# Layer 1's attention scores in 64-row tiles, a merged last gate/up block, smaller first loads and a new stage order, in a four-layer cross-attention kernel on eight cores

## The edit

- Self and cross scores of layer 1 use matmuls with 64 contraction rows (`half(i)`), which hold 4 heads of self attention and 8 of cross attention. The keys are copied for 4 heads instead of 8 (self, in two feature groups) and for 8 instead of 16 (cross, one copy operation instead of two). Both score banks of a tile are filled in one stage. The keys of self and cross attention no longer share a buffer. The probabilities' product with the values has one bank and one drain instead of two.
- The inner width of gate/up is padded to 704. The last chunk has three 128-column blocks (gate, a half of gate with a half of up, up) instead of four; ScalarE copies the half of up to other partitions. The last down block keeps the high part in rows 0 to 63 and the low part in rows 64 to 127, over doubled weight rows, and takes two matmuls instead of three.
- The constants come in two loads, the gate bias as one row, token types as one row and positions in 64 rows. The first matmul no longer waits for the constants.
- All streams and the banks have a new order of stages.

```diff
-GU_CHUNKS = GU_N // CHUNK
-W1_DOWN = W1_GU + NI // 2 * GU_N
+GU_LAST = 3 * GU_N // 4
+W1_DOWN = W1_GU + 2 * GU_N + GU_LAST
+GU_STARTS = [W1_GU, W1_GU + GU_N, W1_GU + 2 * GU_N, W1_DOWN]
...
-        K1 = tiles("k1", [P, NC, NB, NH // NC, S])
+        K1 = tiles("k1", [P, 2, NC * NB * 4, S])
...
+        K_self = [t[:, 0].rearrange("p (c b h) s -> p c b h s", c=NC, b=NB) for t in K1]
+        K_cross = [t[:, 1].rearrange("p (b h) s -> p b h s", b=NB) for t in K1]
...
+        up_rest = [t[0:S, D:D + P] for t in e[1]]
...
-        def spread_keys(eng, g, c, src, own):
-            shape = [P, NB, NH // NC, S]
+        def spread_keys(eng, to, src, own, n):
+            shape = [P, NB, n, S]
             keys = src.rearrange("p (b s) -> p b s", b=NB).unsqueeze(2).broadcast_to(shape)
-            return eng.tensor_tensor(K1[g][:, c], keys, own.unsqueeze(1).unsqueeze(3).broadcast_to(shape), ALU.mult)
+            return eng.tensor_tensor(to, keys, own.unsqueeze(1).unsqueeze(3).broadcast_to(shape), ALU.mult)
 
         def spread_self(eng, g, c):
-            return spread_keys(eng, g, c, KT[g][:, c, :], cst[:, C_HS:C_HS + NH // NC])
-
-        def spread_cross(eng, g, c):
-            return spread_keys(eng, g, c, KcT[g][:], cst[:, C_HC + c * NH // NC:C_HC + (c + 1) * NH // NC])
+            return spread_keys(eng, K_self[g][:, c], KT[g][:, c, :], cst[:, C_HS:C_HS + 4], 4)
+
+        def spread_cross(eng, g):
+            return spread_keys(eng, K_cross[g], KcT[g][:], cst[:, C_HC:C_HC + 8], 8)
+
+        def half(i):
+            return slice(i * 64, (i + 1) * 64)
...
-            for to, name, src in ((cT_all[:], "cT", "ctx_T"), (w0[:, 0:W0_GATE], "w0_mem", "w0_mem"), (cst[:], "cst", "constants"),
-                                  (xT_all[:], "xT", "x_T"), (w0[:, W0_GATE:], "w0_gate", "w0_gate"), (par[:], "par", "params"), (x_all[:], "x", "x_rows"),
-                                  (ids[:], "ids", "ids"), (media_u8[:], "media", "media")):
+            for to, name, src in ((cT_all[:], "cT", "ctx_T"), (w0[:, 0:W0_GATE], "w0_mem", "w0_mem"), (cst[:, 0:C_I2T], "cst", "constants"),
+                                  (xT_all[:], "xT", "x_T"), (bias_row[:], "bias", "bias"), (tok[:], "tok", "tokens"),
+                                  (w0[:, W0_GATE:], "w0_gate", "w0_gate"), (pos_ids[:], "pos", "pos"), (x_all[:], "x", "x_rows"),
+                                  (cst[:, C_I2T:C_N], "cst2", "constants2"), (par[:], "par", "params"), (media_u8[:], "media", "media")):
...
-                pe.wait_ge(s_load["par"], 16)
+                pe.wait_ge(s_load["bias"], 16)
                 pe.wait_ge(s_load["xT"], 16)
                 pe.wait_ge(s_load["w0_gate"], 16)
                 pe.wait_ge(s_set["const"], 1)
-                mm(ps[:, 0:D], [(ones_row[:], par[0:1, A_BIAS:A_BIAS + D])] +
+                mm(ps[:, 0:D], [(ones_row[:], bias_row[:])] +
...
-            def l1_s(g, c):
-                ps, done = fill(pe, f"s{c}", g)
+            def l1_s(g):
+                to = [fill(pe, f"s{i}", g) for i in range(2)]
                 read(pe, "qT", g)
-                pe.wait_ge(s1[g][f"k{c}"], 1)
-                nc.tensor.matmul(heads(ps[:]), bf_masks[:, C_I2T:C_I2T + P],
-                                 bf_masks[:, C_CAUSAL:C_CAUSAL + S].unsqueeze(1).broadcast_to([P, NH // NC, S]),
-                                 start=True, stop=False)
-                for b in range(NB):
-                    last = nc.tensor.matmul(ps[of_sequence(b), :], qT[g][:, c, of_sequence(b)],
-                                            K1[g][:, c, b].rearrange("p h s -> p (h s)"), start=False, stop=True)
-                last.then_inc(done, 1)
+                pe.wait_ge(s_set["masks"], 2)
+                pe.wait_ge(s1[g]["k0"], 1)
+                pe.wait_ge(s1[g]["k1"], 1)
+                for ps, _ in to:
+                    nc.tensor.matmul(heads(ps[:]), bf_masks[:, C_I2T:C_I2T + P],
+                                     bf_masks[:, C_CAUSAL:C_CAUSAL + S].unsqueeze(1).broadcast_to([P, NH // NC, S]),
+                                     start=True, stop=False)
+                for c in range(NC):
+                    for b in range(NB):
+                        last = [nc.tensor.matmul(to[i][0][of_sequence(b), c * 4 * S:(c + 1) * 4 * S], qT[g][half(i), c, of_sequence(b)],
+                                                 K_self[g][half(i), c, b].rearrange("p h s -> p (h s)"), start=False, stop=c == NC - 1)
+                                for i in range(2)]
+                for i in range(2):
+                    last[i].then_inc(to[i][1], 1)
...
-            def l1_pv(g, c):
-
-                ps, done = fill(pe, f"pv{c}", g)
+            def l1_pv(g, i):
+
+                ps, done = part_of("pv", g, i, 2)
                 read(pe, "v", g)
-                read(pe, f"t{c}", g)
+                read(pe, f"t{i}", g)
                 for b in range(NB):
                     for j in range(NJ):
-                        r = c * NJ + j
-                        last = mm(ps[j * 2 * HD1:(j + 1) * 2 * HD1, of_sequence(b)], [(V1[g][:, b, r, :], probs(g, r, b))])
-                last.then_inc(done, 1)
+                        c, q = divmod(j, 2)
+                        at = 2 * i + q
+                        last = mm(ps[at * 2 * HD1:(at + 1) * 2 * HD1, c * P + b * S:c * P + (b + 1) * S],
+                                  [(V1[g][:, b, c * NJ + at, :], PT[i][g][:, j * P + b * S:j * P + (b + 1) * S])])
+                if done:
+                    last.then_inc(done, 1)
...
-            def l1_cs(g, c):
-                ps, done = fill(pe, f"c{c}", g)
-                pe.wait_ge(s1[g][f"k{c}"], 2)
+            def l1_cs(g):
+                to = [fill(pe, f"c{i}", g) for i in range(2)]
+                pe.wait_ge(s1[g]["kc"], 1)
                 read(pe, "cq", g)
                 for b in range(NB):
-                    last = nc.tensor.matmul(ps[of_sequence(b), :], qT[g][:, 0, of_sequence(b)],
-                                            K1[g][:, c, b].rearrange("p h s -> p (h s)"), start=True, stop=True)
-                last.then_inc(done, 1)
+                    last = [nc.tensor.matmul(to[i][0][of_sequence(b), :], qT[g][half(i), 0, of_sequence(b)],
+                                             K_cross[g][half(i), b].rearrange("p h s -> p (h s)"), start=True, stop=True)
+                            for i in range(2)]
+                for i in range(2):
+                    last[i].then_inc(to[i][1], 1)
...
             def l1_gu(g, c):
                 ps, done = fill(pe, f"gu{c}", g)
-                pe.wait_ge(s_split[1], (c + 1) * GU_CHUNKS)
+                pe.wait_ge(s_split[1], (GU_STARTS[c + 1] - W1_GU) // CHUNK)
                 read(pe, "x3T", g)
-                for u in range(2):
-                    for i in range(2):
-                        at = lambda n, k: c * GU_N + ((2 * u + n) * KD + k) * 2 * P + i * P
-                        last = mm3(ps[:, (2 * u + i) * P:(2 * u + i + 1) * P],
-                                   [(split_weight(1, at(n, k), P), [y16[g][:, l, n, k, :] for l in range(2)])
-                                    for n in range(2) for k in range(KD)])
+                blocks = 3 if c == 2 else 4
+                for i in range(blocks):
+                    at = lambda n, k: GU_STARTS[c] - W1_GU + ((n * KD + k) * blocks + i) * P
+                    last = mm3(ps[:, i * P:(i + 1) * P],
+                               [(split_weight(1, at(n, k), P), [y16[g][:, l, n, k, :] for l in range(2)])
+                                for n in range(2) for k in range(KD)])
                 last.then_inc(done, 1)
 
             def l1_down(g, c):
                 ps, done = part_of("down", g, c, NI // 2)
                 pe.wait_ge(s_split[1], (W1_DOWN - W1_GU) // CHUNK + 2 * (c + 1))
                 read(pe, f"gu{c}", g)
-                last = mm3(ps[:], [([h16[g][:, l, f, :] for l in range(2)], split_weight(1, W1_DOWN - W1_GU + f * 2 * D, 2 * D))
-                                   for f in range(2 * c, 2 * c + 2)], start=c == 0, stop=c == NI // 2 - 1)
+                w = lambda f: split_weight(1, W1_DOWN - W1_GU + f * 2 * D, 2 * D)
+                full_blocks = range(2 * c, 2 * c + 2) if c < 2 else range(4, 5)
+                last = mm3(ps[:], [([h16[g][:, l, f, :] for l in range(2)], w(f)) for f in full_blocks], start=c == 0, stop=False)
+                if c == 2:
+
+                    last = mm(ps[:], [(h16[g][:, 0, 5, :], part) for part in w(5)], start=False)
...
-            pe.wait_ge(s_load["cst"], 16)
             l0_memory(0)
             l0_memory(1)
             l0_scores(0)
+            setup_shares(0)
             l0_scores(1)
             l0_gate_x(0)
             l0_probs(0)
-            l1_ckv(1)
+            l0_probs(1)
             l0_read(0)
             setup_rope(0)
-            l0_probs(1)
+            l1_ckv(0)
             l0_gate(0)
+            l0_gate_x(1)
+            l1_ckv(1)
             l0_read(1)
```

(252 more changed lines are left out.)

192 lines of the change are left out of this document (79 added, 113 removed), and 47 rows, old and new, of the table BANK_USES.

## What the kernel has to compute

```python
# x [32, 64, 256]; ctx [32, 64, 128]; 16 heads in every layer but L0
# L0: one-head memory attention and a sigmoid gate, then RMS norm
m = ctx @ W_mem.T;  a = softmax(x @ m.T / 16) @ m
x = rmsnorm(x + sigmoid([x, a] @ W_gate.T + b_gate) * a) * norm_w
# L1: two experts (v, l), chosen per token by vm, from the token types
q, k, v = where(vm, rms(x) @ v_qkv, rms(x) @ l_qkv)       # 3 x 256, head size 16
x += where(vm, c @ v_dense, c @ l_dense)                  # c = causal attention(rotary(q), rotary(k), v)
x += attention(rms(x) @ cq_w, ctx @ ckv_w) @ cdense_w     # 128 wide, head size 8
x += where(vm, (silu(h @ v_gate) * (h @ v_up)) @ v_down, # h = rms(x), inner width 688
               (silu(h @ l_gate) * (h @ l_up)) @ l_down)
# L2, L3: masked cross attention to ctx (head size 64), then gelu MLP of width 1024
x += tanh(attn_gate) * (attention(ln(x) @ Wq, ctx @ Wkv, mask) @ Wo)
x += tanh(ff_gate) * (gelu(ln(x) @ W1) @ W2)
```

## Where the time went without the edit

| | |
|---|---|
| time, median of 3 | 185.0 us (184.86 to 185.09) |
| the profiled execution | 186.35 us, span 184.5 us (cores 182.0 to 184.5) |
| TensorE matmul busy | 161.2 us, 87% |
| VectorE, ScalarE, GpSimd busy | 121.0, 120.4, 93.7 us |
| chain that ended last | PE 60%, DVE 14%, ACT 10%, issue 6%, POOL 5%, DMA 2% |

### Profiler output for the unedited kernel

One profiled execution on the slowest core, in us unless ns is written; L12 is line 12 of the kernel. 1 busy time (PEld: TensorE's weight loads), 2 busy tenths in 40 slices (PEclk: granted clock), 3 DMA queues, 4 the chain that ended last, 5 costly groups with the idle time before them and its releaser, 6 DMA issues.

```text
span 184.5 us, 4598 instructions; the slowest of 8 cores (182.0 to 184.5 us)
## 1 busy us (share of the span) xinstructions
PE 161.2 (87%) x1780; PEld 125.1 (68%) x1780; DVE 121.0 (66%) x269; ACT 120.4 (65%) x358; POOL 93.7 (51%) x92
## 2 busy tenths in 40 slices
PE   0899989899858766969999999999999999978893
PEld 0687876367224333948796787789799986967792
DVE  0062368998889818776779695757647687567631
ACT  2245778578779877746460369969886598973440
POOL 8910368496995898977793143546305300042000
PEclk9999999999999999999999999999999999999999
DMA  5999999999900180000048400000000000000001
GB/s 90 293 333 322 334 338 357 318 343 334 299 24 0 43 306 0 4 0 0 4 124 281 169 4 0 4 0 5 0 4 0 4 0 4 0 4 0 4 0 57
DMA packets 4196, 20.30 MB, mean 110 GB/s; under 512 B 592, under 2 KB 1488, under 8 KB 2512
## 3 DMA queue, kind: packets, MB, share of 16 engines
q1 hardware_dynamic: 4176, 20.02, 33.4%
HBM read 19.75 MB, written 0.26 MB: 109 GB/s over the span
## 4 chain that ended last, share of the span: by engine, by line
PE 60%; DVE 14%; ACT 10%; issue 6%; POOL 5%; DMA 2%; SPq 0%; POOLq 0%; ACTq 0%
PE bank_C L373 16%; PE bank_A L373 11%; PE bank_D L373 10%; PE bank_B L373 10%; ACT e L946 5%; POOL wA L1636 3%; PE bank_A L650 2%; DMA cst<-in_constants 2%; DVE e L1351 2%; DVE mx L1333 2%; DVE k L323 2%; POOL wB L1636 1%; PE bank_A L502 1%; DVE mx L1336 1%; PE bank_C L502 1%
## 5 line engine op out<-in xcount | busy, mean ns | idle before, releaser
L1636 POOL TENSOR_TENSOR wA<-wA 128x512 f16<-128x512 f32 x34 | 40.9, 1214 | 37.8 <-ACT wA L862 31.5
L1636 POOL TENSOR_TENSOR wB<-wB 128x512 f16<-128x512 f32 x16 | 19.6, 1231 | 9.9 <-ACT wB L862 9.8
L1600 POOL TENSOR_TENSOR stats<-stats,neghalf 128x1 f32<-128x1 f32 x16 | 9.1, 569 | 12.8 <-DVE stats L1226 12.0
L1351 DVE TENSOR_TENSOR e<-e,mx 128x512 f32<-128x512 f32 x16 | 12.5, 784 | 0.5
L862 ACT ACTIVATE wB<-wB 128x512 f16<-128x512 f32 x16 | 10.1, 636 | 3.6 <-POOL wB L1636 3.6
L373 PE MATMUL bank_A<-wB,at 128*128 128x256 f16 x96 | 11.6, 272 | 0.0
L1410 DVE CAST wA<-wA 128x512 f16<-128x512 f32 x18 | 10.1, 585 | 1.5 <-POOL wA L1636 1.5
L946 ACT ACTIVATE e<-bank_A,mx 128x64 f32<-128x64 f32 x32 | 9.5, 329 | 1.5 <-DVE mx L1336 1.5
L862 ACT ACTIVATE wA<-wA 128x512 f16<-128x512 f32 x16 | 10.1, 637 | 0.5 <-POOL wA L1636 0.4
L373 PEld LDWEIGHTS bank_A<-wB,at 128*128 128x128 f16 x96 | 9.2, 98 | 1.3 <-issue 0.4
L1605 POOL TENSOR_SCALAR stats<-stats 128x1 f32<-128x1 f32 x8 | 2.5, 307 | 14.5 <-ACT pT L878 14.4
(11 more groups left out here) (335 smaller groups left out, 460.1 us busy)
## 6 DMA issues: line engine op xcount, KB each, us to landing
wB<-in_w SPq DMA_DIRECT2D x5, 1024.0 KB, 31.8
wA<-in_w SPq DMA_DIRECT2D x5, 1024.0 KB, 16.9
wA<-in_w SPq DMA_DIRECT2D x2, 1536.0 KB, 11.4
wA<-in_w SPq DMA_DIRECT2D x1, 1792.0 KB, 27.3
wA<-in_w SPq DMA_DIRECT2D x2, 512.0 KB, 9.0
w<-in_w_gate SPq DMA_DIRECT2D x1, 512.0 KB, 6.4
wB<-in_w SPq DMA_DIRECT2D x1, 512.0 KB, 7.6
w<-in_w SPq DMA_DIRECT2D x1, 512.0 KB, 9.7
```

The costliest lines, as they stand in the source:

```text
L1351: nc.vector.tensor_tensor(heads(e[c][g][:]), heads(e[c][g][:]), mx[c][g][:, 0, :].unsqueeze(2).broadcast_to([P, NH // NC, S]), ALU.mult).t ...
L1600: nc.gpsimd.tensor_tensor(stats[g][:, 9:10], stats[g][:, 8:9], neghalf[:], ALU.pow).then_inc(sems["r"], 1)
L1636: nc.gpsimd.tensor_tensor(lo, loaded_chunk(n, i), hi, ALU.subtract).then_inc(s_split[n], 1)
```

## A guess before measuring

The prediction took TensorE, busy 87% of the span, to bound the kernel. Its terms, 1.5 + 1.4 + 2.5 + 1.75, were summed as 7.1 us off 185.0, giving 177.9, rounded up to 178.2 us (8 in 10: 175.3 to 182.3).

## Measured

New time over old: 1.0114, so slower.

| | before | after |
|---|---|---|
| time, median | 185.05 us (184.86 to 185.21) | 187.23 us (186.62 to 187.97) |
| ratio | | 1.0114, 95% interval 1.0083 to 1.0144 |
| profiled execution | 186.35 us, span 184.5 | 186.62 us, span 184.7 |
| spans of the eight cores | 182.0 to 184.5 us | 178.6 to 184.7 us |

A forecast was written before the change was run, and what follows sets the result against it.

The forecast's parts named there:

- The earlier start: First matmul no longer waits for the constants; work begins about 1.7 us earlier, counted as 1.5 us.
- The key spread: Layer 1: a tile's key spread, 2.89 us on the chain, handles half the elements, saving 1.4 us.
- the scores in 64-row tiles: Layer 1 self and cross scores: each group takes about half, 4.2 us of TensorE, 2.5 us on the chain.
- the order of stages: New order of stages may win or lose a microsecond or two; nothing added, forecast rounded up slightly.
- Gate, up and down: Last gate/up block saves 0.67 us per tile, last down part 0.2 us; 1.75 us for two tiles.
- The strongest way to the other side: 64-row tiles stream one after the other, filler and bank reuse open new waits: about 186.5 us; chance of slower 0.08.

## Looking back

### Why the prediction was wrong

The forecast was 178.2 us (175.3 to 182.3), faster with a chance of 0.89; the kernel took 187.23 us, 1.1% slower.

**The main cause is TensorE's granted clock.** The changed kernel starts TensorE at 3.3 to 4.8 us instead of 5.2 to 6.2 us, as the first matmul no longer waits for the constants, and then leaves it standing for 0.34 to 2.73 us behind two share matmuls that wait for token types. On four of eight cores the clock then fell from 2.4 to 1.2 GHz at 10.3 to 10.5 us and stayed there for 6 to 13 us, with TensorE busy nearly all the while. These were the four cores with the longest pauses, 1.62 us and more, against 1.49 us and less on the others. They ended at 182.5 to 184.7 us, the four that kept the clock at 178.6 to 179.4 us, and the slowest core is the time. With four unread matmuls put in that pause and nothing else changed, no core fell in that stage and the ratio to the kernel before went from 1.0114 to 0.9984 (0.9952 to 1.0016). A second fall, on all cores between 50 and 78 us where layer 1 waits between its short matmuls, costs another 1.1 us: with that stretch filled too, the granted clock showed no fall on any core, the time was 183.92 us and the ratio 0.9924 (0.9899 to 0.9950). The change is then a gain, of 1.4 us.

The clock turns the sign, but it isn't the whole miss. The forecast added up gains of 7.1 us (its terms make 7.15), and with both fillers 1.4 us are left of them. The kernel took 9.0 us more than forecast, and the fillers took back 3.3 of them. Even with no fall, 183.92 us lies outside the range. Of the rest the traces show 1.6 us given back ahead of the gate/up block and a start that came to nothing (both below). The kernel with both fillers also takes 2.0 to 3.0 us more than its longest span, the kernel before about 1.8 us; no trace shows why.

The Trainium skill, on the page "TensorE: Matmul & The Clock Gate", section "What's actually happening", describes a gate that passes the array's clock at half or full rate according to how busy TensorE has been of late; by that rule, an early start with a pause behind it is a risk and not a gift. The traces agree with the two levels and with the risk: outside falls the stretches show 1.00, inside them 0.50, and filling the pauses removed every fall. They don't bear out that a busy TensorE soon has the full rate again: on core 5 the granted clock stayed at 0.50 from 10.5 to 24 us with TensorE busy 94 to 100% of the time.

Point by point:

- *The earlier start is worth 1.5 us.* Failed, and this is the step that turned the sign. It took a start made earlier for time won, with nothing lost at TensorE's next wait. Only the four cores that kept the clock won anything: the transposes in front of layer 1's projections started at 21.97 us there, before at 22.4 to 24.6 us with 23.4 us in the middle. On the other four the pause behind the early start brought the clock fall, and the transposes started at 25.7 to 28.1 us. With both fillers, which keep the clock but take TensorE's time, they started at 22.7 to 24.2 us, no earlier in the middle than before. Two runs show this from both sides: with a wait added that starts TensorE at 6.3 to 6.9 us, the changed kernel was faster, 185.35 us and ratio 1.0020; and with the early start alone in the kernel before (and one copy on ScalarE moved for it), two of its eight cores fell, one of them to a span of 185.2 us where the others had 181.6 to 182.6.
- *The key spread, 1.4 us, and the scores in 64-row tiles, 2.5 us on the chain.* The mechanism was right. The key copies of tile 0 take 1.53 us on VectorE and 1.10 us on GpSimd, in parallel, instead of 1.22 and 3.00 us. The self scores of a tile take 1.0 us instead of 2.0, with four 64x64 tiles starting within 0.02 us of each other. From the transposes to the first dense matmul of tile 0 the kernel takes 19.38 us instead of 21.7 us on five of the eight cores before, which saves 2.3 us. With all score matmuls made twice and the first pause filled, that stretch took 1.1 us longer and the kernel about 1.3 us, so the score time does lie on the path. The cross scores come behind the dense matmul, and what they save is lost in the next term.
- *What I did not count: 1.6 us given back.* From there to the first gate/up block the new kernel takes 27.45 us instead of 25.89. With both fillers and no fall of the clock it still took 27.4 to 27.6 us, and no core of the changed kernel took less than 27.39, so neither the clock nor the fillers make it. The order of stages is the likely reason. The trace shows one part: tile 0's state is updated by the cross attention 2.5 us earlier, 61.9 against 64.4 us, but the gate/up block starts only 1.7 us earlier, with ScalarE's work on its rows behind a weight copy and the other tile's work. No run moved that stage, so this part is read and not tested. The forecast had set the order of stages at nothing, give or take a microsecond or two, so this is its second wrong term, within what it allowed.
- *Gate, up and down, 1.75 us.* Right: from the first gate/up block to the end, six of the eight cores took 109.7 to 109.9 us instead of 111.5 to 111.8.
- *The strongest way to the other side.* The forecast named 64-row tiles that run one after the other, together with new waits, at 186.5 us. The tiles weren't it. The price of a new wait was taken to be its own length. The pause of 1.62 us cost the slowest core some 6 us, by the clock behind it (first dense matmul of tile 0 at 47.51 us, against 41.35 us on a core that kept the clock).

What stays open: how fast the changed kernel is at full clock without fillers. The fillers take TensorE time of their own, 2.2 us at one point on one core, so it would be somewhat below 183.92 us, an estimate that no run tests. And how long a pause TensorE can have is not settled: in the changed kernel 1.49 us left the clock alone and 1.62 us did not, but with the share matmuls moved all cores had pauses of 0.93 to 1.32 us, and three of the eight fell. In the kernel before with the early start alone a core fell behind 0.88 us while three kept the clock behind 1.08 to 1.16 us. What makes the second thin stretch is open as well.

### What to carry to other kernels

An earlier first matmul is worth what the next stage in TensorE's queue can use of it. Ask what TensorE waits for next, and put work whose operands are there in between, or start later. Read the granted clock of every core and not only the mean: here the falls of four cores of eight hid a change that is otherwise a gain of 1.4 us. Where a thin stretch can't be closed, a few unread matmuls in it are a quick test of what the clock costs, and here it paid: 2.4 us for the first four.

### What the runs showed of the hardware

- Behind a pause of 0.9 to 2.7 us on TensorE, some microseconds after its first matmul, the granted clock fell within 2 us, on some cores and not on others. The kernel before shows it too, on the one core that waits 0.96 us for its parameters.
- The same small VectorE step, 256 numbers of one partition, took 0.60 us on one core and 3.24 us on another, while GpSimd ran its memsets. No run changed those memsets, so that they are the reason is read from the timeline alone.
- Once down, the clock stayed at 0.50 for up to 13 us, with TensorE 94 to 100% busy in the records (core 5, 10 to 24 us). On two other cores of the same execution it was back after 6 us.
- Busy shares in the records don't tell where the clock will fall: from 66 to 70 us TensorE was busy 2.72 of 4 us before (core 7), with the full clock, and 3.76 of 4 us after (core 1), at 0.72. A low clock lengthens the records, and so looks like more work.
- The granted clock reads 1.00 from the start of the span, and yet TensorE's first matmuls are slow in every kernel here. In the kernel before (core 7) the same group of four 128x128 f32 matmuls, the scores of layer 0, took 1.06 us at 8.96 us and 0.66 us at 9.92 us, with 1.00 in the column both times. So the column alone doesn't show at what rate TensorE's first microseconds of work ran.
